# A polynomial graph layer with top-4 selection: the 74-row tile moved from fifth to eighth place, and the first row vector sent earlier

**Trace summary.** The page is one execution under the profiler, slowest core; times in us unless marked ns, Lnnn a source line. Parts: engine busy times, 40 slices in busy tenths (PEclk is TensorE's granted clock), DMA queues, the critical chain, the costliest instruction groups (busy, mean ns, idle before and its releaser), DMA issues.

```text
span 221.1 us, 3703 instructions
## 1 busy us (share of the span) xinstructions
PE 211.1 (95%) x1406; PEld 116.7 (53%) x1406; DVE 163.1 (74%) x291; ACT 50.6 (23%) x68; POOL 78.8 (36%) x87
## 2 busy tenths in 40 slices
PE   7999799999999999999999999999999999999942
PEld 6665455454555555555455555555577655546632
DVE  2886997109991599919999999999659077099894
ACT  4687897213002000001120011110020261000001
POOL 4336798001000000000864845747512404505440
PEclk9999999999999999999999999999999999999995
DMA  6999399969802950060000100000000100100010
GB/s 206 390 307 414 112 167 195 176 155 221 151 0 82 229 103 0 1 183 6 16 20 12 27 18 19 19 18 21 23 12 9 27 0 10 14 0 18 17 33 6
DMA packets 34280, 19.00 MB, mean 86 GB/s; under 512 B 31470, under 2 KB 31478, under 8 KB 34266
## 3 DMA queue, kind: packets, MB, share of 16 engines
q1 hardware_dynamic: 31134, 16.69, 30.6%
q0 software_dynamic: 1536, 1.40, 2.8%
q10 hardware_dynamic: 1596, 0.73, 1.2%
HBM read 11.67 MB, written 0.71 MB: 56 GB/s over the span
## 4 chain that ended last, share of the span: by engine, by line
PE 79%; DVE 13%; DMA 3%; ACT 2%; issue 1%; ACTq 0%; DVEq 0%
PE acc L746 70%; PE acc L824 6%; DMA prod<-wt_dram 3%; DVE RL L479 2%; DVE prod L598 2%; PE acc L760 1%; ACT RH L336 1%; DVE row_b L618 1%; DVE prod L668 1%; DVE RH L473 1%; DVE idx L605 1%; DVE prod L592 1%; DVE RT L486 1%; DVE top L647 1%; PE acc L867 1%
## 5 line engine op out<-in xcount | busy, mean ns | idle before, releaser
L746 PE MATMUL acc<-RH,RT 128*128 128x512 f16 (+3 forms) x651 | 143.7, 348 | 1.4 <-DVE RL L479 1.4
L746 PEld LDWEIGHTS acc<-RH,RT 128*128 (+1 forms) x651 | 62.6, 98 | 60.0 <-issue 2.7
L319 POOL DMA_INDIRECT row_b<-y_scratch,idx x44 | 52.1, 1184 | 108.2 <-DVE idx L605 95.5
L746 PE MATMUL acc<-RL,RT 128*128 128x512 f16 (+5 forms) x341 | 85.5, 347 | 0.0
L746 PEld LDWEIGHTS acc<-RL,RT 128*128 (+3 forms) x341 | 33.0, 97 | 30.4
L542 DVE SCALAR_TENSOR_TENSOR row_b<-A,row_a 128x1354 bf16<-128x1354 f32 (+1 forms) x11 | 16.5, 1567 | 10.8 <-DMA row_a<-col_scratch 10.8
L393 ACT ACTIVATE prod<-acc,t1s 128x1354 f32<-128x1354 f32 x8 | 11.1, 1387 | 51.9 <-PE acc L746 39.6
L582 DVE SCALAR_TENSOR_TENSOR prod<-A,c,prod 128x1354 f32<-128x1354 f32 (+1 forms) x9 | 14.5, 1610 | 10.5 <-ACT prod L399 6.3
L598 DVE TENSOR_TENSOR prod<-prod,row_a 128x1354 f32<-128x1354 f32 (+5 forms) x14 | 17.7, 1267 | 5.3 <-DMA row_a<-col_scratch 4.9
L542 DVE SCALAR_TENSOR_TENSOR row_a<-A,row_b 128x1354 bf16<-128x1354 f32 (+1 forms) x11 | 16.5, 1565 | 6.9 <-DMA row_b<-col_scratch 6.9
L479 DVE SCALAR_TENSOR_TENSOR RL<-A,rdS,RH 128x1354 f16<-128x1354 f32 (+1 forms) x11 | 18.2, 1652 | 3.9 <-ACT RH L336 3.4
(11 more groups left out here) (107 smaller groups left out, 103.6 us busy)
## 6 DMA issues: line engine op xcount, KB each, us to landing
A<-adj_dram SPq DMA_DIRECT2D x8, 677.0 KB, 13.6
row_a<-col_scratch SPq DMA_DIRECT2D x2, 677.0 KB, 4.3
row_b<-y_scratch,idx POOLq DMA_INDIRECT x44, 2.5
row_b<-col_scratch SPq DMA_DIRECT2D x1, 677.0 KB, 4.5
A<-adj_dram SPq DMA_DIRECT2D x2, 320.0 KB, 4.9
A<-adj_dram ACTq DMA_DIRECT2D x1, 357.0 KB, 3.8
A<-adj_dram SPq DMA_DIRECT2D x1, 357.0 KB, 6.2
prod<-xt_dram SPq DMA_DIRECT2D x1, 338.5 KB, 4.6
```

What stands on the lines that cost most here:

```text
L319: pool.indirect_dma_start(z[0:m, q % 2, k, :], None, y_dram[:, :], bass.IndirectOffsetOnAxis(ap=idx[0:m, q % 2, k:k + 1], axis=0)).then_in ...
L746: last = nc.tensor.matmul(acc[0:m, place, to:to + z_ - a], RT[0:rows_k, block_k, bass.ds(i * P, m)], moving[0:rows_k, k, a:z_], start=k == ...
```

**Old kernel.**

- median of 3 runs: 224.19 us (224.01 to 225.22)
- the profiled execution, its own time: 222.97 us
- its span in the trace: 221.1 us
- TensorE matmul (PE) busy: 211.1 us, 95%
- VectorE (DVE) busy: 163.1 us, 74%
- GpSimd (POOL) busy: 78.8 us, 36%
- ScalarE (ACT) busy: 50.6 us, 23%
- chain that ended last: PE 79%, DVE 13%, DMA 3%, ACT 2%
- mean granted TensorE clock: 0.989

**Reference program.**

```python
def _laplacian(A):
    d = jnp.sum(A, axis=-1)
    dinv = 1.0 / jnp.sqrt(d)
    return A * dinv[:, None] * dinv[None, :]

def _poly(A, theta):
    t = jax.nn.sigmoid(theta)
    P = jnp.eye(A.shape[-1]); seg = P
    for i in range(theta.shape[0]):      # two terms
        seg = seg @ A
        P = P + seg * t[i]
    return P

S = _laplacian(adj)                      # adj: 1354 x 1354, fp32
S = _poly(S, theta)                      # I + t0 S + t1 S @ S
S = _laplacian(S)
rank = jnp.argsort(jnp.argsort(-S, axis=-1), axis=-1)
S = S * jnp.where(rank < 4, 1.0, 0.0)    # the four largest of a row
out = _layernorm(x + (S @ x) @ W.T + b)  # x: 1354 x 64
```

**Change tried.** The 74-row tile is loaded and prepared after tile 6 instead of after tile 3, and its K step follows tile 7's in the joint computation of tiles 0 and 1 (before, it followed tile 5's); in all other products the K steps follow `ORDER`. On SyncE the transposes of tiles 2 and 3 come ahead of the copies for the 74-row tile, the first row vector ahead of the transposes of tile 4 and of the 74-row tile. GpSimd adds the identity to the last two tiles one step earlier in its loop, ahead of the gathers it followed.

```diff
-    ORDER = [0, 1, 2, 3, T - 1] + list(range(4, T - 1))
+    ORDER = [0, 1, 2, 3, 4, 5, 6, T - 1] + list(range(7, T - 1))
...
+            transpose_by_dma(2)
+            transpose_by_dma(3)
             sp.wait_ge(lo_ready, at[T - 1])
             sp.wait_ge(mixed_ready, at[T - 1])
             sp.dma_start(RH[LAST:LAST + DUP, T - 1, :], RH[0:DUP, T - 1, :]).then_inc(dup_landed, 16)
             sp.dma_start(RH[LAST + DUP:P, T - 1, :], RH[DUP:K1, T - 1, :]).then_inc(dup_landed, 16)
             sp.dma_start(RL[LAST:K2, T - 1, 0:N], RH[K1:LAST, T - 1, :]).then_inc(dup_landed, 16)
-            transpose_by_dma(2)
-            transpose_by_dma(3)
             transposed([2])
-            transpose_by_dma(T - 1)
+            to_every_partition(0, row_a)
             transposed([3])
             transpose_by_dma(4)
-            to_every_partition(0, row_a)
+            transpose_by_dma(T - 1)
             transposed([4])
...
+            def add_eye(place, written):
+
+                pool.wait_ge(first_order, written)
+                nc.gpsimd.tensor_tensor(place, place, ident[:, :], ALU.add).then_inc(diag_added, 1)
+
             for q, i in enumerate(SEQ):
                 m = rows(i) if q < T - 1 else P
-                if q >= T - 2:
-                    eye = (prod[:, q % SLOTS, i * P:(i + 1) * P] if q == T - 2
-                           else late[:, LATE + i * P - NE:LATE + (i + 1) * P - NE])
-                    pool.wait_ge(first_order, 1 if q == T - 2 else 3)
-                    nc.gpsimd.tensor_tensor(eye, eye, ident[:, :], ALU.add).then_inc(diag_added, 1)
+                if q == T - 3:
+                    add_eye(prod[:, (T - 2) % SLOTS, SEQ[-2] * P:(SEQ[-2] + 1) * P], 1)
+                if q == T - 2:
+                    add_eye(late[:, LATE + SEQ[-1] * P - NE:LATE + (SEQ[-1] + 1) * P - NE], 3)
                 pool.wait_ge(picked, q + 1)
...
-            for k in (2, 3, 4, 5, T - 1, *range(6, T - 1)):
+            for k in (2, 3, 4, 5, 6, 7, T - 1, 8, 9):
                 pe.wait_ge(*hi_of(k))
                 pe.wait_ge(lo_ready, at[k])
```

**Predicted.** The prediction took TensorE's matmul stream to bound the kernel: 224.19 us less the 1.38 us wait for tile 4, nothing added, gives 222.8 us, range 222.2 to 224.0 us.

**After the run.** The kernel now needs 1.1% less time.

The changed kernel took 221.81 us, median of 6 runs (221.50 to 222.20), against 224.66 us for the kernel before in its runs beside it (224.01 to 225.22): ratio 0.9891, 95% interval 0.9864 to 0.9918. In a later comparison it took 222.01 us against 223.91 us: ratio 0.9915, interval 0.9891 to 0.9940. So it is faster by 1.9 to 2.85 us by the medians, about 1%. The profiled execution took 221.85 us, with a span of 220.0 us.

A forecast was written before the change was run, and what follows sets the result against it.

The forecast's parts named there:

- TensorE bounds the kernel, and its matmul stream must start or end earlier: From 27.68 us TensorE's matmuls run unbroken until the tail; only an earlier start or end of that stream counts.
- Tile 4 ready at about 24.0 us, so the wait goes whole: Tile 4, prepared fifth, is ready over 2 us before TensorE wants it, so the 1.38 us wait goes whole.
- The wait is worth its 1.38 us: TensorE's wait for tile 4's low part, 26.30 to 27.68 us, goes whole with nothing added: 1.38 us gained.
- Tile 4's bigger load would land about 0.8 us later, inside ScalarE's idle time: ScalarE sums tile 4 in the 74-row tile's place; load about 0.8 us later, against 1.21 us of ScalarE idle time.
- The earlier row vector starts VectorE's row sums some 8 us sooner, off the path: VectorE's row sums start some 8 us sooner through the earlier row vector, off the path.
- The sum, 224.19 us less 1.38 us: Whole kernel: 224.19 us less the 1.38 us wait for tile 4 gives 222.8 us.
- The fear of a stall on the loads or the copied rows, 225.5 us: TensorE waits if tile 4's load or the 74-row tile's copied rows come some 3 us too late: about 225.5 us.
- GpSimd's additions move nothing: GpSimd's additions of the identity move between gathers; VectorE's chain in the tail stays as long as it was.

**Why the prediction was right on the direction, and where it missed.**

The measured gain, 2.85 us and 1.9 us in two comparisons by the medians, has two causes. The main one is TensorE's wait for the low part of tile 4: 1.38 us before and none after. With a wait of 1.3 us put back into the changed kernel it took 222.74 us beside 223.88 us for the kernel before, where the changed kernel on another chip took 222.01 us beside 223.91 us; that is 0.8 us of gain lost by the medians, and 1.3 us by the ratios (0.9972 and 0.9915, whose intervals, 0.9949 to 0.9996 and 0.9891 to 0.9940, don't meet). The second is that the first row vector leaves SyncE earlier, and this one also decides whether the first gain arrives at all.

- **TensorE bounds the kernel, and its matmul stream must start or end earlier: right.** The stream has no break after the change, and VectorE takes the tenth product at 192.17 us instead of 193.77 us.
- **Tile 4 ready at about 24.0 us, so the wait goes whole: right.** It was ready at 24.06 us, and TensorE went on at 26.2 us without a wait.
- **The wait is worth its 1.38 us: too small.** Around the wait two groups of matmuls started 2.12 us apart, which start 0.57 us apart in an unbroken stream, so it cost 1.55 us. The same reading prices two waits of the experiments: with a wait for tile 4 put back into the changed kernel, 1.26 us of waiting cost 1.43 us; with the first row vector put back, 2.02 us of waiting for the accumulator cost 2.2 us, and the timed runs lost 2.2 us.
- **Tile 4's bigger load would land about 0.8 us later, inside ScalarE's idle time: right in its effect.** The 0.8 us was given without its source; 54 more rows are 292 KB, which at the 307 and 414 GB/s of the third and fourth slices of the page before take 0.7 to 1.0 us. ScalarE summed tile 4 at 15.37 us without waiting for the load. The copied rows of the 74-row tile were there when its step came at 40.58 us.
- **"The earlier row vector starts VectorE's row sums some 8 us sooner, off the path": this step failed.** They started 6.2 us sooner, at 43.94 us instead of 50.17 us, and they were on the path. Before the change, ScalarE finished emptying the second accumulator at 105.84 us, just as TensorE came to fill it again for tile 5 (the six matmuls there took 1.42 us instead of 1.31 us). The path to it runs from the row vector through both row sums and VectorE's first pick, which frees a slot of `prod`: in all eight traces ScalarE's copy begins 54.3 to 54.9 us after the first row sum begins. A stream of matmuls that comes 1.5 us earlier would have met this wait. With the first row vector put back behind the transposes of the 74-row tile and of tile 4, TensorE waited 2.02 us there and the kernel took 224.19 us, beside 222.01 us for the changed kernel and 223.91 us for the kernel before: the whole gain was gone. With the order of the tiles changed and SyncE's program left as it was, the vector left at 52.95 us, TensorE waited 8.3 us and the kernel took 232.28 us, 8.4 us more than the kernel before. The trace of the kernel before shows no wait of TensorE there, and the prediction took that for margin; there was none.
- **The sum, 224.19 us less 1.38 us, came out too high.** The measured median of 221.81 us lies 0.4 us below the stated range of 222.2 to 224.0 us. Besides the 0.17 us by which the wait was sized too small, the worth of the margin at tile 5 was missing: SyncE's new program and GpSimd's additions without the new order took 0.7 us off (ratio 0.9965, interval 0.9933 to 0.9997), still with the wait for tile 4. GpSimd's additions have no visible part in it, since the changed kernel without them took 221.75 us beside 222.01 us. 0.7 us and 1.55 us make 2.25 us, between the 1.9 us and the 2.85 us measured for the whole change. That the timed runs of the kernel before lost these 0.7 us at tile 5 is an inference: its profiled execution lost 0.11 us there, and no other execution of it left a timeline. That execution was a favourable one, at 222.97 us against a median of 224.19 us. Between the row vector and tile 5 VectorE waits for two more row vectors, 11.8 us in all in that trace and 11.9 to 12.5 us in the seven others. With these waits the accumulator would have come free 0.1 to 0.7 us later.
- **The fear of a stall on the loads or the copied rows, 225.5 us: it didn't come.** By the prediction's own terms 3 us of it would make 222.8 + 3 = 225.8 us. The real danger was a third one, the accumulator at tile 5.
- **GpSimd's additions move nothing: right.** From VectorE's start on the tenth product to TensorE's last transposes it is 21.22 us before as after, and VectorE doesn't wait for the gathers of the tenth product in either trace.

Why the first comparison shows 2.85 us and the second 1.9 us stays open in part; their intervals overlap (0.9864 to 0.9918 and 0.9891 to 0.9940). The mean granted clock of an execution explains some of the spread. In the second comparison all six executions of the changed kernel had 0.987 or less, and only five of the seventeen of the kernel before; those five had a median of 224.92 us, 2.9 us more than the changed kernel's. On the other chip the kernel before took 224.16 us in the median of its nine executions at 0.987 or less and 223.14 us in that of its eight at 0.990 or more. Whether the change itself makes the lower mean more frequent (10 of its 12 executions had 0.987 or less, beside 14 of the 36 of the kernel before for which the clock is known) no run here separates from chance.

**What to carry to other kernels.**

A busy engine without waits has not shown that it has margin: before an order is changed that brings it forward, compare for each buffer it reuses the time when the buffer comes free with the time when it is wanted, and add the change's lead. A wait in a pipelined stream is priced by the distance of the starts around it, less that in the unbroken stream (here 1.55 us for a wait of 1.38 us). Where one queue issues everything in program order, a new order of the tiles moves every later transfer behind the latest wait in that program; change the queue's order with it.

**What the runs showed of the hardware.**

TensorE's clock stayed at full speed (granted 1.00) behind waits of 1.3, 1.4 and 2.0 us. During the wait of 8.3 us it fell: 0.79 in the stretch of the wait, 0.50 in the 1.8 us of matmuls behind it, 0.60 in the next 2 us, 1.00 from 117 us on. It is 1.2 and 2.4 GHz that show as 0.50 and 1.00. The Trainium skill, "TensorE: Matmul & The Clock Gate", Part 1, says that the throttled state is the default one and that activity releases it. This trace agrees: 0.50 to 0.60 from 113 to 117 us, then 1.00 under the same stream of matmuls.

In the last stage, behind 2.9 us of idleness, the clock fell at different points of the work. The last eight matmuls took 1.95 and 1.96 us in two profiled executions of the changed kernel, 1.46 us in that of the same kernel with GpSimd's additions put back, 1.55 us in that of the kernel before, and 1.11 us in that of SyncE's new program without the new order; the four transposes ahead of them began at full clock in some and at half in others. So up to 0.85 us of a single profile's span hangs on where the clock falls, nearly as much as the two spans differ by (1.1 us).
